# The one-hot comparisons of a routed FFN kernel, made by VectorE instead of GpSimd

**Profiler page.** The page is one execution under the profiler, slowest core; times in us unless marked ns, Lnnn a source line. Parts: engine busy times, 40 slices in busy tenths (PEclk is TensorE's granted clock), DMA queues, the critical chain, the costliest instruction groups (busy, mean ns, idle before and its releaser), DMA issues.

```text
span 131.8 us, 2026 instructions
## 1 busy us (share of the span) xinstructions
PE 109.5 (83%) x704; PEld 88.8 (67%) x704; DVE 88.5 (67%) x227; ACT 69.1 (52%) x131; POOL 55.3 (42%) x40
## 2 busy tenths in 40 slices
PE   0893752499554989999997999999999999999991
PEld 0792531277333768779986876878766767899991
DVE  2388999998999978759964225999975764000331
ACT  3334463899875775243296011679956839801100
POOL 7020099999999999899910012040000000000000
PEclk9999777556999999999999999999999999999999
DMA  3939999400000000000000000000000000000022
GB/s 102 270 90 351 345 289 296 135 0 0 0 5 0 2 0 0 0 5 0 0 5 0 0 0 0 2 0 0 5 0 0 0 0 0 5 0 0 5 79 80
DMA packets 7981, 6.82 MB, mean 52 GB/s; under 512 B 786, under 2 KB 6692, under 8 KB 7972
## 3 DMA queue, kind: packets, MB, share of 16 engines
q1 hardware_dynamic: 7808, 6.63, 17.0%
q10 hardware_dynamic: 164, 0.07, 0.2%
HBM read 6.18 MB, written 0.52 MB: 51 GB/s over the span
## 4 chain that ended last, share of the span: by engine, by line
PE 60%; DVE 25%; ACT 8%; issue 3%; DMA 2%; ACTq 0%; DVEq 0%
PE ps L1368 5%; PE ps L1410 5%; PE ps L1397 5%; PE ps L1377 5%; PE ps L1219 3%; PE ps L1327 3%; PE ps L1349 3%; PE ps L1222 3%; PE ps L1328 3%; DVE xqf L787 2%; DVE stat L883 2%; DMA x_sb<-in_x_dram 2%; DVE xql L972 2%; PE ps L1082 2%; PE ps L1353 2%
## 5 line engine op out<-in xcount | busy, mean ns | idle before, releaser
L497 POOL TENSOR_SCALAR permT<-slotrow,slot_id 128x1024 fp32r<-128x1024 f32 x8 | 23.2, 2921 | 0.6 <-PE ps L1222 0.6
L1068 DVE SCALAR_TENSOR_TENSOR dispT<-ps,rowsum,xn 128x128 f32<-128x128 f32 x8 | 2.8, 351 | 15.8 <-PE ps L1410 15.8
L1051 DVE TENSOR_REDUCE rowsum<-ps 128x1 f32<-128x512 f32 x16 | 11.0, 688 | 3.2 <-PE ps L1356 2.2
L678 ACT ACTIVATE hsq<-ps,rowsum 128x512 f32<-128x512 f32 x16 | 11.1, 695 | 1.6 <-DVE rowsum L1051 1.4
L487 POOL TENSOR_SCALAR perm<-iota_s,route 128x1024 fp32r<-128x1024 f32 x4 | 11.6, 2907 | 0.0
L487 POOL TENSOR_SCALAR permT<-iota_s,route 128x1024 fp32r<-128x1024 f32 x4 | 11.3, 2834 | 0.0
L1368 PEld LDWEIGHTS ps<-ident,hsq 128*128 128x128 f32 x64 | 7.9, 141 | 3.8 <-issue 1.9
L503 POOL TENSOR_TENSOR stat<-stat,neghalf 128x2 f32<-128x2 f32 x4 | 2.8, 704 | 18.0 <-DVE stat L1006 18.0
L1183 PE MATMUL ps<-ident,hr 128*128 128x128 f32 x32 | 5.1, 283 | 5.6 <-ACT hr L584 5.5
L1368 PE MATMUL ps<-ident,hsq 128*128 128x128 f32 x64 | 9.6, 272 | 0.2 <-issue 0.2
L1183 PEld LDWEIGHTS ps<-ident,hr 128*128 128x128 f32 x32 | 3.4, 140 | 7.4 <-ACT hr L584 7.2
(11 more groups left out here) (214 smaller groups left out, 292.7 us busy)
## 6 DMA issues: line engine op xcount, KB each, us to landing
wkey<-in_L_cond_w_key_dram SPq DMA_DIRECT2D x1, 2048.0 KB, 8.7
x_sb<-in_x_dram SPq DMA_DIRECT2D x2, 256.0 KB, 3.3
w_sb<-in_L_ffn_w_dram SPq DMA_DIRECT2D x2, 256.0 KB, 4.0
v<-in_L_ffn_w_dram SPq DMA_DIRECT2D x2, 256.0 KB, 9.7
out_dram<-dispT SPq DMA_DIRECT2D x4, 128.0 KB, 2.2
se<-n_L_ffn_slot_embeds_dram SPq DMA_DIRECT2D x1, 256.0 KB, 2.9
w<-in_L_cond_weight_dram ACTq DMA_DIRECT2D x1, 64.0 KB, 2.7
wr<-in_L_cond_w_recept_dram SPq DMA_DIRECT2D x1, 64.0 KB, 2.6
```

The costliest lines, as they stand in the source:

```text
L497: pool.tensor_scalar(permT[:, j, :], slotrow[:, :], slot_id[:, j:j + 1], None, ALU.is_equal)\
L678: act.activation(prob[:, u % PR, :], bank(u % 4), ACT.Exp, bias=rowsum[:, 0, u:u + 1], accum_out=rowsum[:, 1, u:u + 1]).then_inc(exp_ready, 1)
L1051: dve.tensor_reduce(rowsum[:, 0, u:u + 1], bank(u % 4), X, ALU.max, negate=True)\
```

**Timings so far.**

- time, median of 3 executions: 134.38 us (133.86 to 135.61)
- span of the profiled execution: 131.8 us
- PE, TensorE matmul: 109.5 us busy (83%)
- DVE, VectorE: 88.5 us busy (67%)
- ACT, ScalarE: 69.1 us busy (52%)
- POOL, GpSimd: 55.3 us busy (42%)
- DVE busy from 30 to 40 us, 40 to 45 us: 9.28 of 10 us, 4.77 of 5 us
- PE busy from 50 to 55 us, 60 to 65 us: 5.00 of 5 us, 5.00 of 5 us
- GpSimd's comparisons: 16 of 2.8 to 2.9 us each, between 18.6 and 66.4 us

**Reference program.**

```python
e_idx = token_ids.reshape(N).astype(jnp.int32) * HASH_PRIME % E
onehot = (e_idx[:, None] == jnp.arange(E, dtype=jnp.int32)[None, :]).astype(jnp.int32)
pos = jnp.take_along_axis(jnp.cumsum(onehot, axis=0), e_idx[:, None], axis=1)[:, 0] - 1
keep = pos < C
slot = jnp.where(keep, e_idx * C + pos, E * C)
xk_flat = xk.reshape(N, D)
buf = jnp.zeros((E * C + 1, D), dtype=x.dtype).at[slot].set(xk_flat)
expert_in = buf[:E * C].reshape(E, C, D)
h = jnp.square(jax.nn.relu(jnp.einsum('ecd,edf->ecf', expert_in, w_key)))
expert_out = jnp.einsum('ecf,efd->ecd', h, w_value)
out_pad = jnp.concatenate([expert_out.reshape(E * C, D), jnp.zeros((1, D), dtype=x.dtype)], axis=0)
y = out_pad[slot].reshape(B, T, D)
r = jax.nn.sigmoid(jnp.einsum('btd,ed->bte', xr, w_recept))
return r * y
```

**Modification.** VectorE makes all sixteen comparisons. Those of the first kind stand in steps 0 to 7 of its loop, one in each, after the low half of `xk` is taken. The first four of the second kind stand in steps 8 to 11. The last four stand one in each of the four expert groups, ahead of the product that gives `hsq`. The operands, sizes and types are as before. GpSimd keeps the constants, the diagonal product and the powers.

```diff
@@ gpsimd
-            for t in range(T):
-                pool.tensor_scalar(one_hot(t), iota_s[:, :], route[:, 3, t:t + 1], None, ALU.is_equal)\
-                    .then_inc(perm_ready, 1)
             pool.wait_ge(sestat, 2)
             pool.tensor_tensor(rowsum[:, 2, 0:JS], stat[:, 10, 0:JS], neghalf[:, 0:JS], ALU.pow).then_inc(serms, 1)
-            pool.wait_ge(slotrow_ready, NH)
-            for j in range(J):
-                if j >= NP:
-                    pool.wait_ge(disp_added, j + 1)
-                pool.tensor_scalar(permT[:, j, :], slotrow[:, :], slot_id[:, j:j + 1], None, ALU.is_equal)\
-                    .then_inc(permT_ready, 1)
@@ vector
+            def token_rows(t):
+                if t == 0:
+                    dve.wait_ge(const_ready, NCONST)
+                    dve.wait_ge(slot_ready, 1)
+                dve.tensor_scalar(one_hot(t), iota_s[:, :], route[:, 3, t:t + 1], None, ALU.is_equal)\
+                    .then_inc(perm_ready, 1)
+
+            def slot_columns(j):
+                dve.wait_ge(slotrow_ready, NH)
+                if j >= NP:
+                    dve.wait_ge(disp_added, T)
+                dve.tensor_scalar(permT[:, j, :], slotrow[:, :], slot_id[:, j:j + 1], None, ALU.is_equal)\
+                    .then_inc(permT_ready, 1)
@@ the loop over steps
                 if group_ending(s - 5) is not None:
                     take_xk_lo(group_ending(s - 5))
+                if s < T:
+                    token_rows(s)
                 if s == 3:
                     slot_norms()
+                if T <= s < T + NP:
+                    slot_columns(s - T)
@@ the loop over expert groups
                 if q == 1:
                     gate_halves(1)
+                slot_columns(NP + q)
                 dve.wait_ge(hrel_ready, q + 1)
                 dve.tensor_tensor(hsq[:, q, :, :, :].rearrange("p a c n -> p (a c n)"), hrel[:, q % 2, :],
                                   bank(4 + q), ALU.mult).then_inc(hsq_ready, 1)
```

**Outcome.** Slower: a run takes 1.9% more time than it did.

The changed kernel takes 136.43 us (median of 4, 135.87 to 137.1) against 134.19 us for the kernel before beside it: ratio 1.0186, 95% interval 1.013 to 1.0242. It is slower: by 2.2 us between the medians, by about 2.5 us by the ratio. The interval lies wholly above 1 and reaches over both sides of 1.02. The profiled execution spans 135.4 us against 131.8 us; it was the slowest of the changed kernel's four, whose spans lie between 134.1 and 135.4 us.

A forecast was written before the change was run, and what follows sets the result against it. VectorE was taken to bound the token-block loop, TensorE following, GpSimd's comparisons off the path. Loop +2.0, dispatch +0.5 and expert part -1.3 us sum to +1.2: 135.6 us, range 131.8 to 139.5.

The forecast's parts named there:

- the roundings: Token-block loop: four roundings take 3.23 us in the chain, stretched by GpSimd; only 1.2 us counted back, as diagonal product stays.
- The price of a pass: Each 128x1024 comparison on VectorE estimated at 0.69 us, from a 128x512 cast of 0.42 us.
- The loop: Up to the last hidden block's scale: seven comparisons +4.8 us, shortened instructions -2.8, net +2.0 us at the dispatch matmuls.
- the squares: Token-block loop: squares of 1.63 us, stretched while GpSimd runs, give back 0.8 us.
- the clip: Token-block loop: a 128x4 clip takes 0.93 us where it should need 0.15, and gives back 0.8 us.
- The dispatch stage: TensorE is busy; the eighth comparison and four of the second kind fall partly into VectorE's 1.22 us idle: +0.5 us.
- The expert part: Between gate halves and squared activations: last four comparisons +2.8 us, about half ahead of ScalarE's gate chain; net -1.3 us.
- the subtractions: Expert part: two 1.48 us subtractions fall to 0.69 us with GpSimd quiet, -1.6 us; casts beside them save some more.
- GpSimd's stretching is worth far more than the passes: Rival: VectorE's stretching is all GpSimd's doing, roundings return 2.4 us, loop keeps VectorE slack: 131.4 us; no own chance given.
- A slow pass of 1.2 us: Rival: a VectorE comparison runs at one element per clock, 1.2 us: about 139.5 us; no chance of its own given.
- TensorE's clock as the main cause of the loss: Rival of the halved-pass run, not the first prediction: 1.2 GHz stretch, 37 to 46 us, keeps ratio 1.01 or more.

**Why the prediction was right about the outcome, and wrong in two of its steps.**

The measured 136.43 us lies 0.8 us above the forecast 135.6 us and well within 131.8 to 139.5. Within 2% was given the best chance, and the ratio is 1.0186, with an interval that reaches over both sides of 1.02. The loss is about twice the 1.2 us that was forecast.

In what follows, the loop is the stretch of VectorE's work over token blocks from the second to the eighth reduction of a hidden block; the dispatch stage follows it, up to the copy of the dispatched tokens; the expert part goes from there to the first low half of the expert output. A pass is one 128x1024 comparison; the first kind serves the dispatch matmuls, the second the gather.

**Main cause.** The kernel is slower because VectorE has no idle time between about 32 and 49 us, in the loop over token blocks, and the change puts passes of the first kind there, six of them in the loop at 0.66 us each. With these eight passes alone, and no GpSimd pass, the kernel took 135.87 us; with no pass on VectorE and one on GpSimd, 132.65 us; the difference is 3.2 us, and the loop alone grew from 13.37 to 16.95 us. With the passes cut to half their columns the loop was 15.73 us and the ratio to the kernel before 0.9983 in place of 1.0143. Against that, a quiet GpSimd gives back less: 1.2 us with fifteen of its passes taken away and none given to VectorE (ratio 0.9911), and about 1 us more for the last, which ran beside the roundings, by an estimate from that stage. The passes of the second kind cost about 0.6 us more by the medians, whose intervals overlap, and 0.77 us by the dispatch stage.

**The price of a pass: right.** It was estimated at 0.69 us from a cast of half the size; the passes take 0.74 to 0.75 us, and 0.66 us from one start to the next. The Trainium skill, page "VectorE: DVE Perf Modes", section "The perf-mode tier table", has float32 `tensor_scalar` between SBUF tiles at twice the base rate. The trace agrees: 0.74 us for 1024 columns and 0.48 us for 512 is 0.51 ns for a column, about two in each cycle of the 0.96 GHz that the page states.

**The loop: right in its sum, by two errors that cancelled.** The forecast was +4.8 us for seven passes less 2.8 given back by instructions that GpSimd had stretched, +2.0 up to the last block's scale. Measured from the slot numbers on: -0.50 + 2.65 = +2.15 us. The passes cost about 4.35 us, as the first one fell partly into 0.40 us in which VectorE had waited. Given back were only 2.15 us: 0.78 by the roundings in place of the 1.2 foreseen (the diagonal product still runs beside them), 0.77 by the squares as foreseen, 0.42 by two shifts that the forecast didn't name, and 0.18 by the clip in place of 0.8. The clip is the first step that failed. It did fall from 0.93 to 0.17 us, but the reduction behind it had run at the same time. In the kernel before:

```profile
40.53 0.93 DVE L858 TENSOR_SCALAR stat<-stat 128x4 f32<-128x4 f32 x1
40.61 0.85 DVE L883 TENSOR_REDUCE stat<-ps 128x1 f32<-128x512 f32 x1
41.51 0.15 DVE L887 TENSOR_SCALAR stat<-stat 128x1 f32<-128x1 f32 x1
```

and in the changed kernel:

```profile
42.35 0.17 DVE L847 TENSOR_SCALAR stat<-stat 128x4 f32<-128x4 f32 x1
42.43 0.68 DVE L872 TENSOR_REDUCE stat<-ps 128x1 f32<-128x512 f32 x1
43.15 0.15 DVE L876 TENSOR_SCALAR stat<-stat 128x1 f32<-128x1 f32 x1
```

From the clip's start to the instruction behind the reduction it was 0.98 us and is 0.80.

**The dispatch stage: right.** +0.5 us was forecast and +0.62 measured. VectorE's idle time of 1.22 us ahead of a residual shrank to 0.38.

**The expert part: the larger step that failed.** The prediction took the chain of waits there (gate halves, products, then ScalarE's gate) as VectorE's, added 1.4 us of passes, subtracted what the subtractions (1.48 us each, now 0.69) and casts give back, and came to -1.3 us. Measured: -0.21. The instructions did shorten as foreseen (the subtractions by 1.6 us, the casts by 0.8, the products that give `xr` by 0.3), but TensorE's matmuls pace the four groups, at 1.79 us each, and ScalarE's gate chain of 5.0 us follows the last. With VectorE making four passes in this part, and with none, it took 13.13 to 13.14 us. The timeline of TensorE in the changed kernel shows its matmuls back to back:

```profile
62.83 6.75 PE L1285 MATMUL ps<-dispT,wkey 128*128 128x64 f32 x59
69.39 0.48 PE L1293 MATMUL ps<-xqh,wrTh 128*128 128x512 f32 x1
...
70.97 3.77 PE L1305 MATMUL ps<-wval,hsq 128*64 128x128 f32 x64
```

The 0.21 us were all that VectorE held up before. ScalarE's last activation of the four groups, in the kernel before, in the changed one, and with all sixteen passes made by both engines:

```profile
65.95 0.60 ACT L651 ACTIVATE conv<-ps 128x512 f32<-128x512 f32 x1 [1.41 <-DVE hsq L982]
```

```profile
69.62 0.60 ACT L640 ACTIVATE conv<-ps 128x512 f32<-128x512 f32 x1 [1.19 <-DVE hsq L992]
```

```profile
73.74 0.60 ACT L655 ACTIVATE conv<-ps 128x512 f32<-128x512 f32 x1 [2.12 <-DVE hsq L1007]
```

They start 8.33, 8.11 and 9.04 us after the copy of the dispatched tokens. 8.11 us is also what it takes with no pass of VectorE in this part, so that is TensorE's pace, and the changed kernel is at a tie; when both engines are loaded VectorE is late, and the part takes 14.06 us. With the measured -0.2 us in place of -1.3 the forecast sum would have been +2.3 us, and 2.2 to 2.5 us is what was measured; that the other terms add up so well is in part luck, as the loop shows.

**The rivals.** That GpSimd's stretching is worth far more than the passes, with 131.4 us, is refuted: with fifteen of its sixteen passes gone and nothing put in their place the kernel still took 132.65 us, only 1.2 us less than before. A slow pass of 1.2 us, with 139.5 us, didn't occur. TensorE's clock as the main cause of the loss is refuted by the halved passes: 1.2 GHz between 40 and 44 us as with whole ones, and a ratio of 0.9983; some 0.3 us of that kernel's loop may still be the clock's. Whether it moves single executions where VectorE has idle time stays open: in one profile of the kernel with GpSimd making the first kind and VectorE the second, the loop was 0.64 us longer than before when the clock fell there.

**What to carry to other kernels.**

Count an engine's idle time in the stage, not over the span: VectorE was busy 67% of the span and had none to spare in the 17 us where nearly half of the passes went, while four passes beside a dense row of matmuls were free. Where the chain of waits runs through one engine but another is as busy, take the chain as a tie, and ask what the second one would do if the first got faster. Count what a stretched instruction costs from its start to the start of what follows, as its neighbour may have run beside it: the clip lost 0.76 us and gave back 0.18. And time spent on a slow side engine isn't free either: a pass there stretches its neighbour's instructions, here for 1.2 us of the kernel's time with fifteen passes, and for 4.9 us with sixteen where VectorE had its own sixteen too, so price both before moving work one way or the other.

**What the runs showed of the hardware.**

- The same 128x1024 comparison takes GpSimd 2.83 to 3.03 us in the kernel before and VectorE 0.74 us, a factor of 3.8.
- VectorE and GpSimd hold each other up for a part of an instruction. With both making the comparisons, a 128x1024 pass of VectorE ran in 0.74 us wholly inside a GpSimd pass, which grew from 2.85 to 3.33 us; others grew to 1.54, 1.51 and 0.93 us. The Trainium skill, page "SBUF — State Buffer", section "SBUF: two separate sides", calls the shared port pair an exclusive lock for the whole instruction, with the other engine fully blocked. The trace agrees that each can hold up the other, but not that this lasts for the whole instruction: a VectorE instruction was never held for more than about 0.8 us of the 2.85.
- TensorE's granted clock fell to 1.2 GHz a second time, in the changed kernel from about 40 to 46 us; in the kernel before it stayed at 2.4 GHz there. TensorE had been busy 1.09 of 3 us from 36 to 39 us, against 1.62 in the kernel before; but with the passes halved it was 1.72, and the clock fell as well, so what brings it on isn't settled. It fell a second time in every profile with passes of VectorE in the loop, but also in the one with GpSimd's passes there, from 39 to about 45 us, ahead of VectorE's first pass at 51.5 us.
